# First factors of the odd heads read out of PSUM by VectorE instead of ScalarE

### What does this kernel compute?

```python
xn = layernorm(x)                                  # x: 16 sequences x 512 tokens x 128
# attention, 8 heads of 128, chunks of 64 tokens
q = (xn @ Wq.T) per head;  k = (xn @ Wk.T) per head;  v = (xn @ Wv.T) per head
g = sigmoid(xn @ Wg.T + bg)
q = rms_norm(q) * qk_gain;  k = rms_norm(k)
attn  = softmax(where(mask, q @ k.T / sqrt(128), -inf))        # within a chunk
state = state * exp(sum(log g)) + k.T @ v                      # from chunk to chunk
y = (attn @ v + q @ state) @ Wo.T
# gate: a small feed-forward layer over the same xn
r = sigmoid(xr @ Wr.T);  f = r * (relu(xk @ Wk.T) ** 2 @ Wv.T)
out = x + y * silu(f)
```

### What does the change do?

`p_raw` of the odd heads is written by VectorE with `tensor_copy`, that of the even heads by ScalarE as before; sequence 0 stays with ScalarE. The one count of read jobs is replaced by two, one for each engine that reads, and each wait asks for the count of the engine that reads that job. In VectorE's program, heads 1 and 3 are read in stage 2 between the two halves of the state update, and heads 5 and 7 in stage 3 ahead of `pq_stage`. TensorE's order is unchanged.

```diff
+    by_dve = [key[0] == "P" and key[1] > 0 and key[2] % 2 == 1 for key in order]
+    read_by_act = [sum(not v for v in by_dve[:n]) for n in range(len(order) + 1)]
+    read_by_dve = [sum(by_dve[:n]) for n in range(len(order) + 1)]
...
+        def need_read(eng, key):
+            n = job[key]
+            if by_dve[n]:
+                eng.wait_ge(dve_read, read_by_dve[n + 1])
+            else:
+                eng.wait_ge(act_read, read_by_act[n + 1])
...
@@ TensorE, begin(key)
-                need(pe, proj_read, n - 1)
+                if n >= 2:
+                    need_read(pe, order[n - 2])
                 return PJ[n % 2]
...
@@ ScalarE, stages
                 if j == 3:
                     first_factor(s + 1, HB)
-                    first_factor(s + 1, HB + 1)
                 rms_stage(g + 2)
...
                     first_factor(s + 1, 0)
                     f_ln_stage(s)
                     gate_log_stage(s + 1)
-                    first_factor(s + 1, 1)
                     first_factor(s + 1, 2)
-                    first_factor(s + 1, 3)
                     rstd_stage(s + 2)
                 if j == 3:
                     first_factor(s + 1, HB + 2)
-                    first_factor(s + 1, HB + 3)
                     r_abs_stage(s + 1)
...
@@ VectorE, pq_stage and first_factor
                         if j == 0:
-                            dve.wait_ge(proj_read, job["P", s, half * HB + HB - 1] + 1)
+                            need_read(dve, ("P", s, half * HB + HB - 2))
+                            need_read(dve, ("P", s, half * HB + HB - 1))
...
+            def first_factor(s, h):
+                if s < NSEQ:
+                    n = job["P", s, h]
+                    assert by_dve[n]
+                    dve.wait_ge(proj_filled, n + 1)
+                    dve.tensor_copy(p_raw[s % 2][:, h, :], PJ[n % 2][:, :]).then_inc(dve_read, 1)
...
@@ VectorE, stages
                 if j == 0 and s > 0:
                     y_stage(s - 1)
+                if j == 3:
+                    first_factor(s + 1, HB + 1)
+                    first_factor(s + 1, HB + 3)
                 pq_stage(g + 1)
                 if j == 1:
                     ffn_stage(s)
...
                     f_log_stage(s)
                     log_gate_stage(s + 1)
                 state_update(g, 0)
+                if j == 2:
+                    first_factor(s + 1, 1)
+                    first_factor(s + 1, 3)
                 state_update(g, 1)
                 if j == 2:
                     mix_stage(s + 1)
```

More of the change, by code:

```diff
@@ L207, in build @@
         proj_filled = sem("proj_filled")
-        proj_read = sem("proj_read")
+        act_read = sem("act_read")
+        dve_read = sem("dve_read")
         lnms_done = sem("lnms_done")
@@ L284, in spread_stage @@
             def spread_stage(g):
-                sp.wait_ge(proj_read, job["R", g] + 1)
+                need_read(sp, ("R", g))
                 sp.dma_start(factors[g].rearrange("(r t) -> r t", r=NR), rT[g % 2][:, :]).then_inc(factors_out, 16)
@@ L466, in attend @@
                 s, j = divmod(g, NT)
-                pe.wait_ge(proj_read, job["B", g, 1] + 1)
+                need_read(pe, ("B", g, 1))
                 if j == 0:
@@ L700, in first_factor @@
                     act.wait_ge(proj_filled, n + 1)
-                    act.activation(p_raw[s % 2][:, h, :], PJ[n % 2][:, :], ACT.Copy).then_inc(proj_read, 1)
+                    assert not by_dve[n]
+                    act.activation(p_raw[s % 2][:, h, :], PJ[n % 2][:, :], ACT.Copy).then_inc(act_read, 1)
             def squares(g, k):
@@ L711, in squares @@
                                               accum_out=ssq[g % 2][:, k * HB + i:k * HB + i + 1])
-                    last.then_inc(proj_read, 1)
+                    last.then_inc(act_read, 1)
             def rms_stage(g):
                 if g < NG:
-                    act.wait_ge(proj_read, job["A", g, 3] + 1)
+                    need_read(act, ("A", g, 3))
                     act.activation(ln_ms[:, :], ssq[g % 2][:, :], ACT.Ln, bias=eps[:, 1:2], scale=1.0 / DK)\
@@ L726, in rT_stage @@
                     need(act, factors_out, 16 * (g - 1))
-                    act.activation(rT[g % 2][:, :], PJ[n % 2][0:NR, 0:P], ACT.Copy).then_inc(proj_read, 1)
+                    act.activation(rT[g % 2][:, :], PJ[n % 2][0:NR, 0:P], ACT.Copy).then_inc(act_read, 1)
             def v_stage(g, i):
@@ L733, in v_stage @@
                     act.activation(vp[g % 2][:, i * BANK:(i + 1) * BANK], PJ[n % 2][:, :], ACT.Copy)\
-                        .then_inc(proj_read, 1)
+                        .then_inc(act_read, 1)
             def attT_stage(g):
@@ L1078, in v_scaled_stage @@
                 for half in range(2):
-                    pool.wait_ge(proj_read, job["B", g, half] + 1)
+                    need_read(pool, ("B", g, half))
                     hs = slice(half * HB, (half + 1) * HB)
```

### What did one profiled run look like?

The page is one execution under the profiler, slowest core; times in us unless marked ns, Lnnn a source line. Parts: engine busy times, 40 slices in busy tenths (PEclk is TensorE's granted clock), DMA queues, the critical chain, the costliest instruction groups (busy, mean ns, idle before and its releaser), DMA issues.

```text
span 965.2 us, 18030 instructions
## 1 busy us (share of the span) xinstructions
PE 920.4 (95%) x5852; PEld 786.9 (82%) x5852; DVE 727.7 (75%) x1175; ACT 776.0 (80%) x3161; POOL 617.7 (64%) x505
## 2 busy tenths in 40 slices
PE   6889999999999999999999999999999999999996
PEld 5678788888878888788888878888887988878885
DVE  3578686878868688686868868688786869868596
ACT  5778878788788878878788788878878888888762
POOL 0266593847758485593848758485684848669383
PEclk9989999999999999999999999999999999999999
DMA  4212212313212231312313222231312313222230
GB/s 117 100 67 89 96 71 99 111 45 121 89 67 100 87 100 67 98 70 99 111 44 122 89 73 95 96 102 57 122 59 86 110 46 110 89 67 89 89 111 12
DMA packets 40989, 83.69 MB, mean 87 GB/s; under 512 B 3512, under 2 KB 32576, under 8 KB 32704
## 3 DMA queue, kind: packets, MB, share of 16 engines
q1 hardware_dynamic: 40896, 82.53, 24.2%
HBM read 77.80 MB, written 4.72 MB: 85 GB/s over the span
## 4 chain that ended last, share of the span: by engine, by line
PE 79%; DVE 11%; ACT 6%; issue 1%; POOL 1%; SPq 1%; DMA 0%; POOLq 0%; DVEq 0%
PE PJ L329 34%; PE SC L445 11%; PE OUT L473 8%; PE OUT L485 8%; PE BK L459 4%; ACT wqk_in L710 3%; DVE own L1004 3%; PE BK L499 2%; PE BK L500 2%; PE BK L501 2%; DVE own L998 2%; DVE own L995 2%; DVE top L1002 2%; DVE own L994 2%; PE MI L436 1%; PE MI L423 1%
## 5 line engine op out<-in xcount | busy, mean ns | idle before, releaser
L710 ACT ACTIVATE wqk_in<-PJ 128x128 f32<-128x128 f32 x1008 | 263.5, 283 | 32.1 <-PE PJ L329 32.0
L1122 POOL TENSOR_TENSOR att<-own,inv_total 64x512 f32<-64x512 f32 x64 | 122.3, 1910 | 163.4 <-DVE inv_total L1023 142.7
L710 ACT ACTIVATION_READ_ACCUMULATOR wqk_in<-PJ 128x1 f32 x1008 | 216.4, 216 | 0.0
L329 PE MATMUL PJ<-w_hi,xT_hi 128*128 128x512 f32 x384 | 172.8, 450 | 22.8 <-ACT wqk_in L710 22.2
L1095 POOL TENSOR_TENSOR v_lo<-wv_in,v_hi 128x512 fp32r<-128x512 f32 x96 | 148.6, 1571 | 51.4 <-ACT v_hi L636 51.4
L944 DVE TENSOR_TENSOR p_q<-p_raw,spread 128x512 f32<-128x512 f32 x128 | 121.7, 980 | 70.8 <-ACT p_raw L701 68.3
L329 PE MATMUL PJ<-w_lo,xT_hi 128*128 128x512 f32 x384 | 152.4, 397 | 0.0
L329 PE MATMUL PJ<-w_hi,xT_lo 128*128 128x512 f32 x384 | 152.2, 396 | 0.0
L445 PEld LDWEIGHTS SC<-xT,p_q 128*128 128x128 f32 x1024 | 124.1, 192 | 13.5 <-issue 7.7
L473 PEld LDWEIGHTS OUT<-vp,attT 128*128 128x128 f32 x1024 | 125.5, 194 | 6.9 <-issue 1.6
L473 PE MATMUL OUT<-vp,attT 128*128 128x128 f32 x1024 | 126.4, 277 | 0.9 <-ACT attT L741 0.9
(11 more groups left out here) (135 smaller groups left out, 1909.7 us busy)
## 6 DMA issues: line engine op xcount, KB each, us to landing
spread<-factors SPq DMA_DIRECT2D x64, 1024.0 KB, 4.7
xs<-in_x SPq DMA_DIRECT2D x16, 256.0 KB, 5.3
y<-in_x SPq DMA_DIRECT2D x16, 256.0 KB, 2.8
out<-y SPq DMA_DIRECT2D x16, 256.0 KB, 2.3
factors<-rT SPq DMA_DIRECT2D x64, 8.0 KB, 1.3
wqk_in<-in_Wq SPq DMA_DIRECT2D x1, 512.0 KB, 4.6
wqk_in<-in_Wk SPq DMA_DIRECT2D x1, 512.0 KB, 5.7
wo_in<-in_Wo SPq DMA_DIRECT2D x1, 512.0 KB, 4.8
```

The source lines that it names most:

```text
L329: last = pe.matmul(pb[:, :], lhsT, rhs, start=(i == 0), stop=(i == len(hi_lo_pairs) - 1))
L710: last = act.activation(junk[:, i, :], PJ[n % 2][:, i * D:(i + 1) * D], ACT.Square, accum_out=ssq[g % 2][:, k * HB + i:k * HB + i + 1])
L1122: pool.tensor_tensor(att[b][CH:P, :, CH:P], own[b][CH:P, :, :], over(inv_total[b][:, :], CH)[CH:P, :, :], ALU.mult).then_inc(att_b_ready, 1)
```

### How fast was the old version?

| | before |
|---|---|
| device time, median of 3 | 965.64 us (964.54 to 968.22) |
| profiled execution: its own time / span | 966.98 us / 965.2 us |
| PE busy | 920.4 us (95%) |
| PE weight loads busy | 786.9 us (82%) |
| ScalarE (ACT) busy | 776.0 us (80%) |
| VectorE (DVE) busy | 727.7 us (75%) |
| GpSimd (POOL) busy | 617.7 us (64%) |
| granted TensorE clock, mean | 0.994 |
| chain that ended last | PE 79%, DVE 11%, ACT 6% |
| ACT p_raw<-PJ (line 701), 128 times | 76.5 us busy, 598 ns each |

### What was expected?

TensorE was taken to bound the kernel where the change acts. Adding 15 x (2.6 - 0.15) = 37 us to 965.6 gave 1002.6 us; the prediction was 1002 us, with a range of 987 to 1011.

### Did it help?

The kernel now needs 6.4% more time.

The changed kernel took 1029.45 us (median of 4 runs, 1024.2 to 1031.97), against 966.75 us before (4 runs): a ratio of 1.0644, 95% interval 1.0596 to 1.0691. It is 62.7 us slower, outside the range that was given.

A forecast was written before the change was run, and what follows sets the result against it.

The forecast's parts named there:

- Where it would wait, and how long: Stage 2, TensorE: head 3 waits for VectorE to read head 1 at 433.2 instead of 430.6, starting 2.6 us later.
- The place in the program, not the engine: VectorE's program, stage 2: head 1's read stands behind the gate logarithm and first state update, which ran until 432.48.
- The sum 15 x (2.6 - 0.15): Whole kernel: each of 15 prepared sequences loses 2.6 us less 0.15 us of ScalarE relief, 37 us in all.
- Nothing later in the stage gives this back: Stage 2 behind head 3: TensorE's program is in order, so the 2.6 us delay is not recovered.
- Stage 3 neutral: Stage 3, VectorE: with the copy ahead, both scaled first factors are written by about 449.0, so no wait arises.
- ScalarE's relief, 0.15 us a sequence: Evictions removed from ScalarE in stages 2 and 3: its saved time gives TensorE perhaps 0.1 to 0.2 us per sequence.

### Why was the prediction wrong?

The main cause of the measured 62.7 us (966.75 us before, 1029.45 after): in stage 2 of 15 sequences TensorE waits on average 2.66 us (39.9 us in all, in the trace after) for VectorE to read head 1 out of the projection bank, and around the end of each wait its granted clock falls from 1.00 to 0.50 for some microseconds, most of them work, which adds about 22.9 us. The forecast had the first part and lacked the second.

- **Where it would wait, and how long: right.** The step said that head 3 takes the bank of head 1, that VectorE would read head 1 only behind its gate logarithm and first state update, and that head 3 would start 2.6 us late. The trace after has 15 waits for exactly this copy, 2.66 us on average. With heads 1 and 3 put back on ScalarE the kernel took 965.4 us, with its stage 2 back at 16.25 us (20.30 after the change, 16.26 before).
- **The place in the program, not the engine: right.** With the same copies on VectorE but head 1 read three operations earlier, and head 3 ahead of the gate logarithm, the kernel took 970.95 us instead of 1029.45.
- **The sum 15 x (2.6 - 0.15): this step failed.** To the time before, the sum added for each of 15 sequences the 2.6 us wait less 0.15 us of relief for ScalarE. It took a wait of TensorE to cost its length and put the clock behind it at nothing, without a reason. In one stage 2 of the traces, the 13 matmuls from the start of head 3 to the next scores took 3.14 us before, at a granted clock of 1.00, and 4.57 us after, at 0.63 on average. Worked out in half-microsecond windows over all 15 waits, the clock went to 0.50 at or around the end of every one: for 3.4 us in 13 cases and for 6.8 us in 2. The whole of stage 2 grew by 62.8 us over the execution; less 39.9 us of waiting that is 22.9 us, 1.5 us a sequence. The proof that the clock follows from the idling: with 10 matmuls of no use put into each wait, the mean granted clock was 0.995 and the kernel took 1008.1 us, 21 us less than without them. With the measured wait, a model in which a wait costs only its length gives 966 + 15 x 2.66 = 1006 us, nearly what this kernel took.
- **"Nothing later in the stage gives this back": right, but half the question.** Stage 2 grew by more than the wait. What follows a wait may also make it dearer.
- **Stage 3 neutral: right.** The step said that VectorE's waiting for head 7 ahead of both scaled first factors would leave them ready by the time of the scores. Both were written by 478.54 and the scores began at 479.15. Stage 3 took 15.64 us in the median before and after.
- **ScalarE's relief, 0.15 us a sequence: not seen.** A relief of that size would be 2.3 us in all. With heads 5 and 7 alone moved to VectorE, half of the copies that were to give it, ScalarE had 17 us less to do (759.1 instead of 776.0 us busy) and the kernel took 965.4 us against 966.1, a ratio of 0.9992 (0.9983 to 1.0002): no change, or at most 1.6 us faster. The 22 us that TensorE waits for ScalarE's squares stayed the same, 22.2 us before and 22.1 in this kernel. Whatever the term's true size, it is too small to explain the miss.

That the clock behind a wait is part of its price is a known pattern: the Trainium skill, "TensorE: Matmul & The Clock Gate", section "What's actually happening", says that a hardware monitor gates the array's clock by how busy it has been of late, at half or full rate. The traces agree: only the levels 0.50 and 1.00 appear, apart from windows that straddle a change. The section "HAM oscillation — how this bites in real kernels" of the same page of the Trainium skill adds that a loop which idles in each turn pays for the change of clock in each turn; its example waits about 3 to 5 us for a DMA each time. This case agrees on the price in each turn, once for each of 15 sequences at 1.5 us on average, but shorter waits were enough here, 2.12 to 2.86 us.

The averages of the profile before hid this price: the mean clock was 0.994, and the digits by slices showed 9 all through the middle. Its trace shows it, however. Of the 22.2 us that TensorE waited there for ScalarE's squares, 15 waits were of 1.11 to 1.15 us, one in each of 15 sequences, and the clock stayed at 1.00 around every one. One, in the first stage of the execution, was 2.76 us long, and the clock was at 0.50 from about 49.4 to 56.2 us, from within that wait until long behind it, with matmuls of 0.63 us where 0.39 is usual:

```profile
50.82 0.79 PE L329 MATMUL PJ<-w_hi,xT_hi 128*128 128x512 f32 x1 [2.76 <-ACT wqk_in L710]
```

```profile
50.80:55.80 5.00, 4.98 (x12) 3.81 (x13) 4.64 (x7) 3.30 (x9) 4.08 (x4) 0.50 0.33 99
```

A wait of 2.76 us for GpSimd that ended at 956.00 was followed by about 3.4 us at 0.50 too. The forecast wait of 2.6 us was close to these two and far from the 15 short ones, so the lower clock could have been read from the trace before.

### What carries over to other kernels?

A wait on an engine whose clock follows its activity can cost more than its length: here 2.66 us of idling cost 4.2 us, while the waits of 1.1 us in the same kernel left the clock at 1.00. When a change opens a gap in a stream of matmuls, look in the trace before for gaps of about that length and for the granted clock around them, price the work behind the new gap at the clock found there, and widen the range upward.

When an eviction moves to another engine, ask what stands ahead of it in that engine's program, not only whether the engine has time: VectorE had a quarter of the span free and was still 2.6 us late for one copy. With buffers used in turn by two jobs, the copy that counts is the one whose buffer the next job but one takes.

### What did the runs show of the hardware that was not expected?

- The clock can fall after TensorE has resumed. After one of the waits for VectorE's copy, TensorE worked on from 458.93 at 1.00 and was at 0.50 from about 459.9 to 463.3, busy throughout. Of the 15 waits of the changed kernel, 10 were like this, with the fall 0.2 to 1.1 us after work resumed; in the other 5 it came up to 0.7 us before.
- Whether it falls isn't settled by the length of the wait alone. With one wait per sequence added to the kernel before, the clock stayed at 1.00 after waits of 1.55, 1.95 and 1.95 us and fell after the 12 others, the shortest of them 1.95 us as well; what tells them apart was not tested. The waits of the changed kernel, 2.12 to 2.86 us long, all went with a fall.
- A gate logarithm of VectorE on 128 x 32 elements took 183 ns at its fastest and 1024 ns in the median of the kernel before. It was fast once, in the set-up, with GpSimd idle; the 15 others, of 1.02 to 1.03 us, ran while GpSimd was busy. In the stage 2 in which it started at 430.89 it ended at 431.91, 0.04 us after an instruction of GpSimd (431.87). With heads 1 and 3 read earlier it started later within GpSimd's instruction and took 0.42 to 0.43 us in 11 of 15 sequences; the one from 433.31 ended at 433.74, 0.05 us after GpSimd's instruction (433.69). So its length goes with what is left of GpSimd's instruction when it starts. No run changed GpSimd's work alone, so the cause isn't shown; if it had been as fast as in the set-up, the wait would be about 0.8 of its 2.66 us shorter (1.02 less 0.18, an estimate).
